# Fetches of expert weights moved to later ticks, and unit 1's first chunk of k issued behind the row maxima

## The chip, the cores and the metric

One core of a Trainium2 chip runs the whole program. The metric is the device time of one execution in microseconds, the median of the runs shown; lower is better. Beside it stands one profiled execution, from which all rows here are read; times in rows count from the start of its span.

The core has a matrix engine (TensorE, PE; its weight loads are PEld), VectorE (DVE), ScalarE (ACT), GpSimd (POOL), and SyncE (SP), which here only issues DMAs. DMAs issued by SP run on queue q1, those issued by POOL on queue q0; both share 16 DMA engines.

## The reference

The input is x of shape (8, 512, 128). Three layers follow one another, each added to its input:

```
x = x + 0.5 * ffn(layernorm(x))
x = x + attn(layernorm(x))        # attention over dilated segments, 16 heads of 8
x = x + 0.5 * ffn(layernorm(x))
```

Each ffn is a convolution of width 3, attention with 16 heads of 8 over 512 positions, a layernorm, and eight experts whose outputs are weighted by a softmax gate:

```
probs = softmax(x @ gate_w + gate_b)
h = relu(einsum("bsd,edf->bsef", x, w1) + b1)      # w1: 8 x 128 x 512
y = einsum("bsef,efd->bsed", h, w2) + b2           # w2: 8 x 512 x 128
x = layernorm(x + einsum("bse,bsed->bsd", probs, y))
```

All of it is in float32.

## The kernel before

The two ffn layers on eight batches make 16 **units** (u.n = 0 to 15); unit n of the first eight is followed later by a "mid" step, the dilated attention. A unit is spread over about 190 **ticks** in a loop of 64 ticks per iteration (`TICKS`). Five programs, one per engine, walk the same ticks; the table `AT` says at which tick T of a unit each step stands, with T negative while the unit before it is in its first 64 ticks. So tick t of iteration 0 is tick T = t of unit 0 and T = t - 64 of unit 1. Even and odd ticks make rounds of two. Each engine works strictly in this order and waits on semaphores.

Attention goes twice over the scores. In ticks 0 to 62 TensorE makes scores for the row maxima (L1056, into score or hid_y) and DVE takes the maxima (negmax, L881). POOL splits them into two parts (nm_parts, L575), TensorE turns them (L1141), ACT evicts them to `m_rows` (L687), and SP writes them by a DMA into rows of Qp (L469), once for each of four groups, at ticks 20, 36, 52 and 68. From tick 24 (`P2_AT`) TensorE makes scores for the probs (L1076), ACT takes their exponential (L704, L707), and TensorE sums with V into ctx_ps (L1208). The scores for the probs of group g need the `m_rows` of group g.

q and k of a unit are split into parts, written to DRAM (q_parts_dram, k_parts_dram, L453) and read back in another layout into Qp and Kp (L461), in two chunks for the maxima and two for the probs. `LOADS_AT` and, for unit 0, `FIRST_LOADS_AT` say at which tick each chunk is loaded: a key is the tick, the value is (0 for q or 1 for k, 0 for the maxima or 1 for the probs, chunk). A chunk's load waits until the parts have landed in DRAM. All these DMAs are on SP's queue, in the order of the ticks. Unit 1's first chunk for the maxima is 2 x 240 KB each for q and k.

The expert weights are 16 arrays of 256 KB (w1 and w2 of eight experts). POOL fetches each by a DMA (`load_expert`, L527) into one of four slots of gate_b128 (`GATE_RING`); ACT rounds it to its high part (L652), POOL subtracts that for the low part (L563). This pair is called a split here. Four fetches stand in the set-up, the other twelve wait for the split that frees their slot. Before, split k stands at tick 4k of iteration 0, and the fetch of array k + 4 one tick behind it, at ticks 1 to 45. TensorE needs the first eight splits for unit 0's first expert at tick 112, and all 16 from tick 118 on.

POOL also normalises f_xn of unit 1 (L349 at tick 19.5, L357 at tick 23.5 of iteration 0), which TensorE turns at tick 27.5 (L1097). At tick 28 the program puts 12 extra matmuls (L1050) ahead of the scores to keep the clock up.

Of the kernel before, what the change touches and what calls it, by code (L numbers as in the profile page):

```python
# [15 lines left out]
E, FF = 8, 512  # L16
# [29 lines left out]
TICKS = 64  # L46
# [3 lines left out]
RING = 4  # L50
GATE_RING = 4
MID_FIRST = 3
CLOCK_FILL = {k: 12 if k == 14 else 1 if k % 2 == 0 else 0 for k in range(14, 56)}
SECOND_LOAD_AT = -27
BUSY = (20, 5, 5)
# [39 lines left out]
def macaron(nc, x, Wq, bq, Wk, bk, Wv, bv, Wo, bo, conv_w, conv_b, wqkv, bqkv, wo, bo2, ln1_g, ln1_b,  # L95
            gate_w, gate_b, w1, b1, w2, b2, ln2_g, ln2_b, out):
    with ExitStack() as ctx:
# [131 lines left out]
        def chunks(tile):  # L229
# [20 lines left out]
                             for n in range(UNITS)]  # L250
                            + [(TICKS * n + at, g, n, NM_FREE[g]) for at, g in NM_AT.items() for n in range(UNITS)]
                            + [(TICKS * (b + MID_FIRST) + AT[op], op, b, free) for op, free in MID_FREE.items()
                               for b in range(B)], key=lambda use: use[0])
# [3 lines left out]
        def in_iteration(i0, back):  # L257
            if isinstance(back, tuple):
                return MID_FIRST <= i0 - back[1] < MID_FIRST + B
            return 0 <= i0 - back <= LAST_UNIT  # L260
# [12 lines left out]
        def walk(i, parity, i0, unit_tick, mid_tick=None):  # L273


            for t in (h / 2 if h % 2 else h // 2 for h in range(2 * TICKS)):
                for back in (0, -1):
                    if mid_tick and in_iteration(i0, ("mid", back)):
                        mid_tick(t + TICKS * back, Unit(i - back - MID_FIRST, parity), t, i, i0)
                for back in (2, 1, 0, -1):  # L280
# [94 lines left out]
        def chunks_of(n):  # L375

            return LOAD_CHUNKS if n else FIRST_CHUNKS

        def qk_bank(n, k):

            return misc[:] if n else score2[:, k, :]

        SPLIT_EVERY = TICKS // (2 * E)


        FIRST_LOADS_AT = {-19: (0, 0, 0), -16: (1, 0, 0), -7: (0, 0, 1), -6: (1, 0, 1),
                          1: (0, 1, 0), 2: (1, 1, 0), 25: (0, 1, 1), 26: (1, 1, 1)}
        LOADS_AT = {-19: (0, 0, 0), -16: (1, 0, 0), -7: (0, 1, 0), -6: (1, 1, 0),
                    1: (0, 0, 1), 2: (1, 0, 1), 25: (0, 1, 1), 26: (1, 1, 1)}

# [4 lines left out]
        def _(sp):  # L395
# [47 lines left out]
            def tick(T, u, t, i, i0):  # L443

                for k, at in ((0, u.at["f_qs"]), (1, u.at["f_ks"])):
                    if T == at:
                        for use in s["pack_in"]:
                            for chunk_in in use:
                                wait_sp(chunk_in, u.count(CHUNK_LOADS, 0))
                        for part, written in enumerate(("f_p1", "f_p2")):  # L450
                            wait_sp(s[written], u.count(2, k + 1))
                            for run in RUNS[k][part]:
                                sp.dma_start(dram[k][run].rearrange("d h q -> h d q"),  # L453
                                             parts[k][:, part, :].bitcast(F32)).then_inc(s["parts_out"][k], 16)
                if T in LOADS_AT:
                    k, use, chunk = (LOADS_AT if u.n else FIRST_LOADS_AT)[T]
                    lo, hi = chunks_of(u.n)[use][chunk]
                    wait_sp(s["parts_out"][k], u.count(48, 48))
                    wait_sp(s[("a_s1", "a_s2")[use]], (u.n - 1) * 32 + TC * hi)
                    for half, at in enumerate(DATA_AT[use]):  # L460
                        sp.dma_start((Qp, Kp)[k][at:at + PRODUCT_ROWS, lo:hi, :].bitcast(F32)  # L461
                                     .rearrange("p i q -> p (i q)"),
                                     dram[k][:, :, PAIRS * half + lo:PAIRS * half + hi, :]
                                     .rearrange("a d i q -> (a d) (i q)")).then_inc(s["pack_in"][use][chunk], 16)

                if T - 1 in NM_AT:
                    g = NM_AT[T - 1]
                    wait_sp(s["a_mr"], u.count(4, g + 1))
                    sp.dma_start(Qp[MAX_ROW:MAX_ROW + MAX_ROWS, 2 * g:2 * g + 2, :].bitcast(F32), m_rows[:])\  # L469
                        .then_inc(s["a_m_in"], 16)  # L470

                if T == u.at["gate_out"]:
                    wait_sp(s["c_prTs"], u.count(1, 1))
                    wait_sp(s["y_gated"], u.count(8, 0))
                    sp.dma_start(gate_dram.rearrange("e (c t) -> c e t", c=TC), gateT).then_inc(s["gate_out"], 16)
                for e in range(E):
                    if T == (u.at["gate_in"] if e < GATE_RING else u.at["experts"] + DOWN_LAG + 7 + 8 * (e - GATE_RING)):
                        if e == 0:
                            wait_sp(s["gate_out"], u.count(16, 16))
                            if i0 < 2:  # L480
                                sp.wait_ge(s["set_wl"], 2 * E)
                        if e >= GATE_RING:
                            wait_sp(s["y_gated"], u.count(8, e - GATE_RING + 1))
                        sp.dma_start(gate_b128[:, e % GATE_RING, :], gate_dram[e].partition_broadcast(128))\
                            .then_inc(s["gate_in"][e % GATE_RING], 16)

                for n in (u.n, 1):
                    if n > 1 and T == u.at["f_load"] or n == 1 and u.n == 0 and T == SECOND_LOAD_AT:
                        wait_sp(s["f_xT"], n)
                        wait_sp(s["m_stored"], (n - B + 1) * 16)  # L490
                        sp.dma_start(chunks(f_xn), stream_in(n)).then_inc(s["f_in"], 16)
                if T == u.at["e_load"]:
                    wait_sp(s["m_stored"], min(u.n, B) * 16)
                    wait_sp(s["e_stored"], (u.n - B) * 16)
                    sp.dma_start(chunks(resid), stream_in(u.n)).then_inc(s["e_in"], 16)
                if T == u.at["e_store"] and u.n >= B:
                    wait_sp(s["e_x"], u.count(1, 1))
                    sp.dma_start(rows_of(out, u.n % B), chunks(resid)).then_inc(s["e_stored"], 16)
# [11 lines left out]
        def _(pool):  # L510
# [9 lines left out]
            def load_expert(k):  # L520
                src = w1[k] if k < E else w2[k - E].rearrange("(f p) d -> p f d", p=128)
                dst, loaded, _ = staged(k)
                if k >= E:
                    dst = dst.rearrange("p (f d) -> p f d", f=FC)
                if k >= GATE_RING:
                    pool.wait_ge(s["set_wl"], k + 1 - GATE_RING)
                pool.dma_start(dst, src).then_inc(loaded, 16)  # L527
# [28 lines left out]

            def tick(T, u, t, i, i0):

                if i0 == 0 and T == t and t % SPLIT_EVERY == 0:
                    k = t // SPLIT_EVERY  # L560
                    high, low = split_of(k)
                    pool.wait_ge(s["set_wh"], k + 1)
                    pool.tensor_tensor(low, staged(k)[0], high.bitcast(F32), ALU.subtract).then_inc(s["set_wl"], 1)  # L563
                if i0 == 0 and T == t and t % SPLIT_EVERY == 1 and t // SPLIT_EVERY + GATE_RING < 2 * E:
                    load_expert(t // SPLIT_EVERY + GATE_RING)
                if T == u.at["f_rs"]:
                    inv_std("f", u.n)
                    if i0 < 0:
# [66 lines left out]
        def _(act):  # L635
# [9 lines left out]

            def tick(T, u, t, i, i0):

                if i0 == 0 and T == t and t % SPLIT_EVERY == 0:
                    k = t // SPLIT_EVERY
                    src, loaded, value = staged(k)  # L650
                    act.wait_ge(loaded, value)
                    act.activation(split_of(k)[0], src, ACT.Copy).then_inc(s["set_wh"], 1)  # L652

                if T == u.at["f_xh"]:
                    wait(act, s["f_xT"], u.count(1, 1))
                    wait(act, s["f_conv"], u.count(1, 0))
                    if in_iteration(i0, ("mid", 0)):
                        wait(act, s["m_v"], i - MID_FIRST + 1)
                    wait(act, s["pads_zero"], 2)
# [38 lines left out]
                if P2_AT <= T < P2_AT + 64 and (T - P2_AT) % 2 == 0:  # L698
                    k = (T - P2_AT) // 2
# [25 lines left out]
                if T == u.at["prTs"]:  # L725
                    wait(act, s["c_prT"], u.count(1, 1))
                    wait(act, s["gate_out"], u.count(16, 0))
                    wait(act, s["m_x"], min(i - MID_FIRST + 1, B))
                    act.activation(gateT, misc[0:TC * E, 0:128], ACT.Copy).then_inc(s["c_prTs"], 1)
# [13 lines left out]
            def mid(T, b, t, i, i0):  # L743
                if T == AT["m_xh"]:
                    wait(act, s["m_xT"], b.count(1, 1))
                    wait(act, s["f_conv"], b.n + MID_FIRST + 1)
                    act.activation(mxh, misc[:], ACT.Copy).then_inc(s["m_xh"], 1)
# [262 lines left out]
        def _(pe):  # L1010
# [36 lines left out]
            def keep_clock(k):  # L1047

                for _ in range(CLOCK_FILL[k]):
                    pe.matmul(banks_for_max(k)[:, 0, 0:3 * D], cwh[:, 0, :], cwh[:].rearrange("p j o -> p (j o)"),  # L1050
# [39 lines left out]
            def tick(T, u, t, i, i0):  # L1090
# [89 lines left out]
                if 0 <= T < 64 and T % 2 == 0:  # L1180
# [3 lines left out]
                    ready_for_max(u.n, T // 2)  # L1184
                    if 32 * u.n + T // 2 in CLOCK_FILL:
                        keep_clock(32 * u.n + T // 2)
# [100 lines left out]
```

## Time and profile before

| | |
|---|---|
| median of 3 runs | 1558.36 us (1557.6 to 1561.07) |
| profiled execution | 1559.22 us |
| its span | 1557.5 us |
| TensorE busy | 1502.6 us (96%) |
| VectorE busy | 1160.8 us (75%) |
| ScalarE busy | 1121.3 us (72%) |
| GpSimd busy | 1014.9 us (65%) |
| moved on q1 / on q0 | 124.19 MB / 4.20 MB |
| chain that ended last | PE 84%, DVE 8%, issue 3%, SP's queue, DMA, ACT and POOL 1% each |

Most of the span TensorE has no pause, so busy shares over the whole span say little about a change in the first 100 us. There the rows of the timeline are to be read: each names, in brackets, how long its engine sat idle before it and what ended that. The clock granted to TensorE has two levels here, 1.00 (2.4 GHz) and 0.50 (1.2 GHz); windows that hold both show a value between.

### The profile page before, as it was taken

The page shows a single profiled execution, that of the slowest core. Times are in us where ns is not written, and L with a number is a line of the kernel's source. Part 1 is how long each engine was busy: PE and PEld are TensorE (multiplying, and loading weights), DVE is VectorE, ACT ScalarE, POOL GpSimd, SP SyncE. Part 2 cuts the span into 40 slices and gives each one's busy share as a digit, 9 for nine tenths or more (in the row PEclk, how much of TensorE's full clock was granted, in tenths as well). Part 3 has the DMA queues.
Part 4 walks back from the last instruction along what each step waited for, and adds up shares of the span by engine and source line. Part 5 has one row for each costly group of instructions (what it writes and reads, how often), then busy time and mean ns, then how long its engine had stood idle before and what let it go on. Part 6 is the DMA issues. An engine that isn't in the chain of part 4 may idle for free.

```text
span 1557.5 us, 26116 instructions
## 1 busy us (share of the span) xinstructions
PE 1502.6 (96%) x8318; PEld 832.5 (53%) x8318; DVE 1160.8 (75%) x1834; ACT 1121.3 (72%) x1636; POOL 1014.9 (65%) x978
## 2 busy tenths in 40 slices
PE   4888999999999999999999999999999999999997
PEld 3433555555555555555555555555555555555476
DVE  3767677878778787777877778777777777767486
ACT  2466777677776777777677777777777777777776
POOL 3521668767686776868767686776757677667343
PEclk7799999999999999999999999999999999999999
DMA  7433333152332514233142331514323251521111
GB/s 177 119 92 86 96 87 85 49 140 53 81 91 56 130 42 105 74 88 91 49 131 61 81 92 45 141 48 116 83 75 98 69 117 43 142 51 36 41 43 33
DMA packets 75309, 130.06 MB, mean 84 GB/s; under 512 B 10613, under 2 KB 39206, under 8 KB 70566
## 3 DMA queue, kind: packets, MB, share of 16 engines
q1 hardware_dynamic: 73894, 124.19, 31.2%
q0 software_dynamic: 1280, 4.20, 1.0%
q8 instruction: 69, 1.13, 0.3%
q14 instruction: 66, 0.54, 0.1%
HBM read 97.42 MB, written 29.62 MB: 82 GB/s over the span
## 4 chain that ended last, share of the span: by engine, by line
PE 84%; DVE 8%; issue 3%; SPq 1%; DMA 1%; ACT 1%; POOL 1%; DVEq 0%; ACTq 0%; POOLq 0%
PE hid_y L1013 16%; PE ctx_ps L1208 14%; PE hid_y L1017 13%; PE hid_y L1014 13%; PE score L1056 12%; DVE negmax L881 3%; PE misc L1013 2%; PE score L1076 1%; PE misc L1148 1%; DVE x1n L349 1%; PE score L1013 1%; PE misc L1105 1%; PE misc L1164 1%; PE misc L1141 1%; PE misc L1014 1%
## 5 line engine op out<-in xcount | busy, mean ns | idle before, releaser
L881 DVE TENSOR_REDUCE negmax<-score 128x2 f32<-128x1024 f32 x484 | 590.5, 1220 | 239.4 <-PE score L1056 239.4
L592 POOL TENSOR_TENSOR hidl<-hid,hidh 128x512 fp32r<-128x512 f32 x456 | 584.4, 1293 | 258.1 <-DVE hidh L838 140.8
L711 ACT ACTIVATE probs<-score 128x1024 f32<-128x1024 f32 x468 | 479.5, 1024 | 108.7 <-PE score L1076 108.5
L740 ACT ACTIVATE hid<-hid_y,cols 128x512 f32<-128x512 f32 x484 | 330.9, 684 | 161.9 <-PE hid_y L1017 154.2
L1208 PE MATMUL ctx_ps<-probs,V 128*18 128x512 f32 x2048 | 271.5, 602 | 3.2 <-DVE ctxT L888 3.2
L1056 PE MATMUL score<-Kp,Qp 24*128 24x512 f32 x968 | 244.9, 500 | 23.8 <-DMA Kp<-k_parts_dram 16.1
L1076 PE MATMUL score<-Qp,Kp 32*128 32x512 f32 (+1 forms) x1024 | 265.9, 499 | 0.0
L1013 PE MATMUL hid_y<-x1h,w1h 128*128 128x512 f32 x484 | 236.2, 488 | 1.5 <-DVE negmax L881 1.3
L369 POOL TENSOR_TENSOR yacc<-yacc,gated 128x512 f32<-128x512 f32 x127 | 170.6, 1343 | 61.8 <-DVE gated L854 61.8
L737 ACT ACTIVATE hidh<-hid_y,cols 128x512 fp32r<-128x512 f32 x256 | 174.7, 682 | 34.4 <-PE hid_y L1017 31.9
L1056 PEld LDWEIGHTS score<-Kp,Qp 24*128 24x128 f32 x968 | 90.5, 183 | 197.4 <-issue 138.2
L1013 PE MATMUL hid_y<-hidh,w2h 128*128 128x512 f32 x484 | 195.7, 404 | 0.0
L1014 PE MATMUL hid_y<-x1h,w1l 128*128 128x512 f32 x484 | 192.1, 397 | 0.0
L1017 PE MATMUL hid_y<-hidl,w2h 128*128 128x512 f32 x484 | 191.9, 397 | 0.0
L1017 PE MATMUL hid_y<-x1l,w1h 128*128 128x512 f32 x484 | 191.1, 395 | 0.0
L1014 PE MATMUL hid_y<-hidh,w2l 128*128 128x512 f32 x484 | 190.2, 393 | 0.0
L1013 PEld LDWEIGHTS hid_y<-x1h,w1h 128*128 128x128 f32 x484 | 91.9, 190 | 153.1 <-ACT hid L740 95.2
L1013 PEld LDWEIGHTS hid_y<-hidh,w2h 128*128 128x128 f32 x484 | 91.1, 188 | 35.7 <-POOL hidl L592 11.9
L1076 PEld LDWEIGHTS score<-Qp,Kp 32*128 32x128 f32 (+1 forms) x1024 | 98.9, 182 | 11.9 <-ACT probs L707 4.6
L1017 PEld LDWEIGHTS hid_y<-x1l,w1h 128*128 128x128 f32 x484 | 91.2, 188 | 22.2
L1017 PEld LDWEIGHTS hid_y<-hidl,w2h 128*128 128x128 f32 x484 | 90.9, 188 | 22.2
L838 DVE CAST hidh<-hid 128x512 fp32r<-128x512 f32 x228 | 102.1, 448 | 0.0
(203 smaller groups left out, 1828.4 us busy)
## 6 DMA issues: line engine op xcount, KB each, us to landing
gate_b<-gate_dram SPq DMA_DIRECT2D x128, 256.0 KB, 3.6
q_parts_dram<-q_parts SPq DMA_DIRECT2D x48, 256.0 KB, 3.0
k_parts_dram<-k_parts SPq DMA_DIRECT2D x48, 256.0 KB, 3.1
Qp<-q_parts_dram SPq DMA_DIRECT2D x64, 192.0 KB
Kp<-k_parts_dram SPq DMA_DIRECT2D x64, 192.0 KB
Qp<-q_parts_dram SPq DMA_DIRECT2D x30, 240.0 KB
Kp<-k_parts_dram SPq DMA_DIRECT2D x30, 240.0 KB
Qp<-q_parts_dram SPq DMA_DIRECT2D x30, 144.0 KB
```

The source lines that it names most:

```text
L369: eng.tensor_tensor(ya[:], ya[:], gated[:], ALU.add).then_inc(s["y_acc"], 1)
L592: pool.tensor_tensor(hidl[:, n % RING, :], hid[:, n % 2, :], hidh[:, n % RING, :].bitcast(F32), ALU.subtract).then_inc(s["h_lo"], 1)
L711: act.activation(probs[:, n % 2, 2 * j:2 * j + 2, :], score2[:], ACT.Exp, scale=SCALE)\
L737: act.activation(hidh[:, n % RING, :], hid_bank(u, n)[:], ACT.Relu, bias=col(n))\
L740: act.activation(hid[:, n % 2, :], hid_bank(u, n), ACT.Relu, bias=col(n))\
L881: dve.tensor_reduce(negmax[:, g % 2, :, k % 8], banks_for_max(u.count(32, k))[:], AX.X, ALU.max, negate=True).then_inc(s["a_max"], 1)
L1013: pe.matmul(dst, hi, rhi, start=start, stop=False)
L1014: pe.matmul(dst, lo, rhi, start=False, stop=False)
L1017: return pe.matmul(dst, hi, rlo, start=False, stop=stop)
L1056: last = pe.matmul(banks_for_max(32 * n + k)[:, half, :], Qp[first:end, pair, qc * 128:(qc + 1) * 128], Kp[first:end, pair, :], start=True ...
L1076: last = pe.matmul(score2[:, half, :], Kp[first:end, 2 * g + j, kc * 128:(kc + 1) * 128], Qp[first:end, 2 * g + j, :], start=True, stop=True)
L1208: last = pe.matmul(ctx_ps[32 * j:32 * j + 2 * VC, :], V[p][:, kc, HG * half + 2 * bank + pair, VC * place:VC * place + 2 * VC], probs[:, n ...
```

## The change

The diff does two things.

First, splits 4 to 15 stand at ticks 28, 32, ... 72 instead of 16, 20, ... 60, and each fetch of arrays 4 to 15 stands 12 ticks ahead of its split, at ticks 16, 20, ... 60, instead of 1, 5, ... 45. Splits 0 to 3 stay at ticks 0, 4, 8 and 12. Where a split and a fetch share a tick the split stands first.

Second, unit 1 gets a table of its own for its loads. Its only difference to that of the later units is that k's first chunk for the maxima stands at tick -11 instead of -16, eight ticks behind q's (-19). In iteration 0 that is tick 53 instead of 48, so behind the `m_rows` of the third group at tick 52.

```diff
+SPLITS_FROM = 28
...
-        SPLIT_EVERY = TICKS // (2 * E)
+        SPLIT_AT = [4 * k for k in range(GATE_RING)] + [SPLITS_FROM + 4 * k for k in range(2 * E - GATE_RING)]
+        FETCH_AT = {SPLIT_AT[k] - 12: k for k in range(GATE_RING, 2 * E)}
...
+        SECOND_LOADS_AT = {-19: (0, 0, 0), -11: (1, 0, 0), -7: (0, 1, 0), -6: (1, 1, 0),
+                           1: (0, 0, 1), 2: (1, 0, 1), 25: (0, 1, 1), 26: (1, 1, 1)}
         LOADS_AT = {-19: (0, 0, 0), -16: (1, 0, 0), -7: (0, 1, 0), -6: (1, 1, 0),
                     1: (0, 0, 1), 2: (1, 0, 1), 25: (0, 1, 1), 26: (1, 1, 1)}
...
-                if T in LOADS_AT:
-                    k, use, chunk = (LOADS_AT if u.n else FIRST_LOADS_AT)[T]
+                loads = (FIRST_LOADS_AT, SECOND_LOADS_AT)[u.n] if u.n < 2 else LOADS_AT
+                if T in loads:
+                    k, use, chunk = loads[T]
...
-                if i0 == 0 and T == t and t % SPLIT_EVERY == 0:
-                    k = t // SPLIT_EVERY
+                if u.n == 0 and T in SPLIT_AT:
+                    k = SPLIT_AT.index(T)
                     high, low = split_of(k)
...
-                if i0 == 0 and T == t and t % SPLIT_EVERY == 1 and t // SPLIT_EVERY + GATE_RING < 2 * E:
-                    load_expert(t // SPLIT_EVERY + GATE_RING)
+                if u.n == 0 and T in FETCH_AT:
+                    load_expert(FETCH_AT[T])
...
-                if i0 == 0 and T == t and t % SPLIT_EVERY == 0:
-                    k = t // SPLIT_EVERY
+                if u.n == 0 and T in SPLIT_AT:
+                    k = SPLIT_AT.index(T)
                     src, loaded, value = staged(k)
```

The line numbers of the new kernel are up to five higher.

On POOL, before, from the last of the first four splits to the end of unit 1's f_xn (w1l is a split, gate_b a fetch):

```order
L563 TENSOR_TENSOR w1l<-gate_b,w1h 128x512
L527 DMA gate_b<-in_L_ffn_w 128x512
L575 CAST nm_parts<-negmax 128x2x8
L577 TENSOR_TENSOR nm_parts<-negmax,nm_parts 128x2x8
L563 TENSOR_TENSOR w1l<-gate_b,w1h 128x512
L527 DMA gate_b<-in_L_ffn_w 128x4x128
L553 TENSOR_TENSOR f_ve<-f_mv,eps_t 128x4
L555 TENSOR_TENSOR f_ve<-f_ve,minus_half 128x4
L349 TENSOR_TENSOR f_xn<-f_xn,f_mv 128x512
L563 TENSOR_TENSOR w1l<-gate_b,w1h 128x512
L527 DMA gate_b<-in_L_ffn_w 128x4x128
L357 TENSOR_TENSOR f_xn<-f_xn,f_ve 128x512
```

The same place on POOL now:

```order
L568 TENSOR_TENSOR w1l<-gate_b,w1h 128x512 x4
L580 CAST nm_parts<-negmax 128x2x8
L582 TENSOR_TENSOR nm_parts<-negmax,nm_parts 128x2x8
L532 DMA gate_b<-in_L_ffn_w 128x512
L558 TENSOR_TENSOR f_ve<-f_mv,eps_t 128x4
L560 TENSOR_TENSOR f_ve<-f_ve,minus_half 128x4
L350 TENSOR_TENSOR f_xn<-f_xn,f_mv 128x512
L532 DMA gate_b<-in_L_ffn_w 128x512
L358 TENSOR_TENSOR f_xn<-f_xn,f_ve 128x512
```

The first four splits follow one another with no fetch between them, and up to f_xn only two fetches stand where two splits and two fetches stood.

On SP, before, from the second group's row maxima to the first loads for unit 1's probs (24x2560 is unit 1's first chunk for the maxima, m_rows in the fifth row that of the third group):

```order
L469 DMA Qp<-m_rows 4x8x128
L453 DMA q_parts_dram<-q_parts 16x8x512 x3
L453 DMA k_parts_dram<-k_parts 16x8x512 x3
L461 DMA Qp<-q_parts_dram 24x2560 x2
L461 DMA Kp<-k_parts_dram 24x2560 x2
L469 DMA Qp<-m_rows 4x8x128
L461 DMA Qp<-q_parts_dram 24x2048 x2
```

The same place on SP now:

```order
L474 DMA Qp<-m_rows 4x8x128
L457 DMA q_parts_dram<-q_parts 16x8x512 x3
L457 DMA k_parts_dram<-k_parts 16x8x512 x3
L466 DMA Qp<-q_parts_dram 24x2560 x2
L474 DMA Qp<-m_rows 4x8x128
L466 DMA Kp<-k_parts_dram 24x2560 x2
L466 DMA Qp<-q_parts_dram 24x2048 x2
```

The third group's m_rows and k's chunk have changed places. On ACT the splits move with those on POOL; TensorE's and VectorE's orders are unchanged.

## Rows read from the trace of the kernel before

**Rows 1.** Windows by stage: stretch, length, engines' busy us, granted clock, DMA share, GB/s

```profile
280.00:1557.50 1277.50, 1259.94 (x6992) 707.34 (x6990) 971.73 (x1554) 948.05 (x1355) 874.96 (x818) 1.00 0.30 79
```

**Rows 2.** Timeline of TensorE, 34 to 97 us: start, length, operation, idle before

```profile
34.69 0.79 PE L1056 MATMUL score<-Kp,Qp 24*128 24x512 f32 x2 [16.13 <-DMA Kp<-k_parts_dram]
...
49.40 0.79 PE L1076 MATMUL score<-Qp,Kp 32*128 32x512 f32 x2
...
50.91 1.28 PE L1076 MATMUL score<-Qp,Kp 32*128 32x512 f32 x2
53.51 1.09 PE L1097 MATMUL misc<-ident,f_xn 128*128 128x128 f32 x4 [1.32 <-POOL f_xn L357]
...
88.82 0.79 PE L1056 MATMUL score<-Kp,Qp 24*128 24x512 f32 x2 [4.83 <-DMA Qp<-m_rows]
...
89.55 1.91 PE L1208 MATMUL ctx_ps<-probs,V 128*18 128x512 f32 x8
...
94.31 1.05 PE L1208 MATMUL ctx_ps<-probs,V 128*18 128x512 f32 x8
...
96.81 0.50 PE L1056 MATMUL score<-Kp,Qp 24*128 24x512 f32 x2
```

**Rows 3.** Chain of waits, 17 to 36 us: start, length, what

```profile
22.82 5.07 DMA k_parts_dram<-k_parts
...
28.36 6.20 DMA Kp<-k_parts_dram
```

**Rows 4.** DMA queues, 21.3 to 34.7 us: packets, MB, share; issues with median landing

```profile
q1 hardware_dynamic: 1039, 2.36, 63.6%
q0 software_dynamic: 320, 1.05, 32.6%
...
gate_b<-in_L_ffn_w POOLq DMA_DIRECT2D x4, 256.0 KB, 6.2
```

**Rows 5.** Windows of 2 us, columns as in rows 1

```profile
24.00:26.00 2.00, 0.00 (x0) 0.00 (x0) 0.00 (x0) 0.24 (x1) 1.68 (x3) 0.50 0.95 348
...
46.00:48.00 2.00, 0.65 (x2) 0.14 (x2) 1.86 (x8) 1.18 (x3) 1.60 (x4) 0.50 0.04 12
...
86.00:88.00 2.00, 0.00 (x0) 0.00 (x0) 0.00 (x0) 0.00 (x0) 0.49 (x1) 0.59 0.75 160
```

**Rows 6.** Timeline of POOL, 49 to 54 us

```profile
49.91 1.27 POOL L563 TENSOR_TENSOR w1l<-gate_b,w1h 128x512 fp32r<-128x512 f32 x1
51.47 0.81 POOL L527 DMA_DIRECT2D gate_b<-in_L_ffn_w  x1 [0.29 <-POOL w1l L563]
52.31 1.05 POOL L357 TENSOR_TENSOR f_xn<-f_xn,f_ve 128x512 f32<-128x512 f32 x1
```

**Rows 7.** Timeline of SP's DMA issues, 46 to 82 us

```profile
46.25 0.73 SPq L469 DMA_DIRECT2D Qp<-m_rows  x1
...
80.24 1.07 SPq L461 DMA_DIRECT2D Kp<-k_parts_dram  x2
81.69 0.68 SPq L469 DMA_DIRECT2D Qp<-m_rows  x1
```

**Rows 8.** Chain of waits, 0 to 190 us

```profile
81.69 6.99 DMA Qp<-m_rows
...
146.71 0.72 PE hid_y L1013
```

**Rows 9.** DMA queue of SP, 81.7 to 88.8 us

```profile
q1 hardware_dynamic: 206, 1.06, 73.7%
```

**Rows 10.** DMA packets, 47.5 to 48.0 us: the 16 KB of m_rows

```profile
DMA packets 36, 0.02 MB, mean 33 GB/s; under 512 B 4, under 2 KB 36, under 8 KB 36
```

**Rows 11.** Timeline of ACT behind tick 64

```profile
99.30 0.60 ACT L704 ACTIVATE probs<-score 128x512 f32<-128x512 f32 x1 [0.77 <-PE score L1076]
```

**Rows 12.** ACT's part of a split: ns min/median/max, first and last start

```profile
L652 ACT ACTIVATE w1h<-gate_b x8: 612/624/631, 19.0 to 55.1; 128x512 fp32r<-128x512 f32 x8
```

**Rows 13.** The page's DMA issues: count, KB each, median us to landing

```profile
k_parts_dram<-k_parts SPq DMA_DIRECT2D x48, 256.0 KB, 3.1
```

## The prediction

> **What bounds the kernel now.** I read the windows by stage first, then TensorE's timeline with the idle time ahead of each row, then the chain of waits, and last the DMA queues of the two stretches in which a DMA ends a wait. From 280 us on TensorE is busy 1259.94 of 1277.50 us [rows 1]: a delay or a gain at the start moves the end by as much, and nothing in this change touches that part. The start is another matter. TensorE waits 16.13 us for unit 0's first chunk of k, 1.32 us for the normalised rows of unit 1 (f_xn, from POOL), and 4.83 us for the row maxima of the third group (m_rows) [rows 2]. These three waits are what the change can reach.
>
> **The first chunk of k (removed: four fetches beside it).** The chain runs through two DMAs: the third of unit 0's k_parts writes, 5.07 us, then, after its landing, the load of Kp, 6.20 us [rows 3]. Between 21.3 and 34.7 us the queue of the fetches (q0) took 32.6% of the 16 engines' time, q1 with all the rest 63.6%: together the engines were full [rows 4]. The change takes the four fetches of that stretch (1.05 MB) out and issues nothing in their place. Priced by share that gives 0.326 x 13.4 = 4.4 us; priced by bytes at the best rate a window here reached, 348 GB/s [rows 5], 1.05 MB is 3.0 us. I take 4.0, nearer to the share, because the engines were busy on packets of both queues the whole way. The later loads of this chain keep their cover: by 46 to 48 us they have drained (DMA share 0.04) [rows 5], before the first scores for probs at 49.40 [rows 2], and both ends move forward together.
>
> **POOL's splits before f_xn (moved behind it).** POOL now runs a split of 1.27 us at 49.91 in front of the last step of f_xn, which ends at 52.31 + 1.05 = 53.36 [rows 6]. In the new order two splits leave this place and only the fetch issues (0.8 us each) stay. Taking only the later split with the 0.29 us behind it gives 53.36 - 1.56 = 51.8, before TensorE is ready at 50.91 + 1.28 = 52.19 [rows 2]. So the whole 1.3 us of the wait goes; next late is TensorE itself.
>
> **m_rows in front of k's chunk (SP's order).** SP issues unit 1's k chunk (two DMAs of 240 KB) at 80.24 and m_rows at 81.69, behind it in the same queue [rows 7]. m_rows takes 6.99 us to land [rows 8]. With nothing ahead, the same 16 KB issued at 46.25 [rows 7] had moved before 48.0 [rows 10]. In the new order only q's chunk is ahead. In the stretch of that landing q1 moved 1.06 MB in 7.1 us, 149 GB/s [rows 9]: k's 0.49 MB is 3.3 us of it; at 348 GB/s it would be 1.4 us, and no more than the wait of 4.83 can go. I take 3.3, so TensorE resumes near 85.5 where it resumed at 88.82, with 1.5 us of the wait left behind q's chunk. SP's own order adds no wait: m_rows still follows ACT's eviction, and k's chunk has its data in DRAM by then.
>
> The fetches are now beside this. Before, one stood at tick 45; now they stand at ticks 44, 48, 52, 56 and 60, and the one of tick 48 issues just ahead of m_rows. A fetch is 256 KB, at the 254 GB/s of the first stretch (1.05 + 2.36 MB in 13.4 us, [rows 4]) 1.0 us of the engines. Packets of q0 and q1 ran side by side there rather than one queue after the other, so I let it cost m_rows between nothing and 1.0 us and take nothing, since the remainder in front of it is q1's own.
> The Trainium skill (DMA: Bandwidth & Descriptors, section on queues, rings and completion order) says each DMA engine goes round the queue rows with work and drains a whole packet of descriptors before it switches; by that rule m_rows would give up one turn to the fetch, up to that 1.0 us, and the sum below would be 8.5 instead of 9.5. The trace agrees with the sharing; no row here shows the length of a turn.
>
> **The clock after that wait.** The granted clock of 86 to 88 us is 0.59 [rows 5], so 2.4 GHz fell to 1.2 in the idle time, and the work after 88.82 ran slow: the ctx group took 1.91 us there and 1.05 at 94.31 [rows 2]. If the idle time is 1.5 instead of 4.83 us I expect no fall. What that gives lies between the 0.86 of that one group and 2.7, half of the 5.5 us from 88.82 to 94.31 if all of it were bound by the clock; the rounds there also wait for ACT's probs, so I take 0.9. If the fall stays, 0. The first rise of the clock may shift against the work by some tenths either way; I take nothing.
>
> **What is moved and costs nothing.** ACT's splits of 0.62 us [rows 12] at ticks 16, 20, 24 go in effect to ticks 64, 68, 72; in ticks 28 to 60 as many stand as before. At 99.30, after tick 64, ACT idles 0.77 us for TensorE before a round's probs [rows 11], which hides one; if that cover is gone, 3 x 0.62 = 1.9 us. POOL has no other work of its own there. TensorE reads the last split at unit 0's first expert, 146.71 [rows 8], 50 us after tick 64. A fetch on POOL waits for the split that frees its slot, and that split stands ahead of it on POOL in any case.
> Unit 1's k chunk is issued some 2 us later. TensorE needs it at tick 64, 96.81 before [rows 2]; with the wait 3.3 and the slow clock 0.9 shorter that is 92.6. Before, it had landed by 88.7 (m_rows, behind it, landed then); one or two fetches more make 89.7 to 90.7. Spare: about 2 us, price nothing.
>
> **Sum.** 4.0 + 1.3 + 3.3 + 0.9 = 9.5 us. The profiled execution took 1559.2, 0.9 above the median of the runs, so 1549.7 for it and **1548.8** for the median.
>
> **Rivals.**
> *The moved fetches take the place of the wait* (0.17). Five fetches from tick 44 to 60 are 1.3 MB, 5 us of full engines, just where q's and k's chunks and m_rows are in flight. If m_rows lands as late as now, its wait and the slow clock stay and only 4.0 + 1.3 remain: 1553.1. For it: in that stretch q1 was slower (149 GB/s) than at the start. Against: most of these fetches are issued after m_rows.
> *The loads run at their unshared times* (0.12). A k_parts write lands in 3.1 us in the median of the run [rows 13]. With the same for the load of Kp, the first term is 5.07 + 6.20 - 6.2 = 5.1; with all of 4.8, the 1.3 and the 0.9 it is 12.1: 1546.3. Against: the queue q1 alone took nearly two thirds of the first stretch.
> The Trainium skill (same page, section on the anatomy of one DMA) gives 2.0 us plus the bytes over 436 KB per us for a DMA of POOL's kind; as an estimate from it, 256 KB would be 2.6 us and the chunk of 192 KB 2.45, a first term of 6.2 and 1545.2. The fetches of that stretch, 6.2 us each in company [rows 4], don't bear it out there, and no row shows that load alone.
> *The first load doesn't get faster* (0.05). If Kp's load is held by its own few long rows rather than by the fetches, 4.0 goes; and with m_rows held by the fetches 1.3 is left: 1557.1, no change.
> *Unit 1's k chunk comes too late* (0.03). Now issued behind m_rows and beside the fetches of ticks 48 to 60, it would hold TensorE at tick 64. It costs from a landing at 92.6 on, a microsecond each; the gain of 9.5 is gone at 102, some 20 us after its issue, and slower by 0.2% needs 105: then 1562. The longest landing in these rows is 6.99 us.
>
> **How the numbers follow.** Forecast 0.63. With all terms at the upper ends (5.1, 1.3, 4.8, 2.7) the sum gives 1544.5; with the lower ones (3.0, 1.3, 1.4, 0) 1552.7; the range takes in the first rival's 1553.1 too: 1544.5 to 1553.5. A change of 0.2% (3.1 us) is about what a measurement of this kernel can tell from none. Faster by more: 0.63 + 0.17 + 0.12 = 0.92; within: 0.05; slower: 0.03.
>
> **What would show it.** First score row near 30.7 instead of 34.69, and the q0 row gone between 21 and 34 us; transposes of f_xn without a wait on POOL; m_rows' DMA at some 3.7 us in the chain and the idle time before tick 56 at 1.5; granted clock 1.00 through that stretch; no wait for Kp at tick 64; ACT's splits at ticks 64 to 72 without idle TensorE behind them. Wrong, if the first score comes at 33 or later, if m_rows still takes 6 us, or if Kp is a releaser in unit 1.

## The result and the profile after

| | before | after |
|---|---|---|
| median | 1558.8 us (1555.52 to 1561.17, 16 runs) | 1551.45 us (1549.36 to 1558.59, 16 runs) |
| ratio | | 0.9958, interval 0.9947 to 0.9968 |
| span of the profiled execution | 1557.5 us | 1548.8 us |

The kernel got faster by 7.35 us by the medians and by 8.7 us between the two profiled executions; 9.5 had been forecast. The time lies within the range, but not all of the terms behind it came out as forecast. The timeline of TensorE after, with the idle time before a row in brackets (the rows that answer to [rows 2]):

```profile
29.44 0.79 PE L1061 MATMUL score<-Kp,Qp 24*128 24x512 f32 x2 [10.73 <-DMA Kp<-k_parts_dram]
...
46.87 1.11 PE L1102 MATMUL misc<-ident,f_xn 128*128 128x128 f32 x4
47.63 3.52 PE L1055 MATMUL score<-cwh 128*128 128x384 f32 x12
...
78.36 0.79 PE L1061 MATMUL score<-Kp,Qp 24*128 24x512 f32 x2 [1.94 <-DMA Qp<-m_rows]
...
84.72 1.91 PE L1213 MATMUL ctx_ps<-probs,V 128*18 128x512 f32 x8
...
87.86 0.50 PE L1061 MATMUL score<-Kp,Qp 24*128 24x512 f32 x2
```

The first score comes 5.25 us earlier, the transposes of f_xn (L1102) no longer wait, and the wait for m_rows of the third group is 1.94 us, not 4.83. Tick 64 stands at 87.86 where it stood at 96.81. But from 78.36 on the work is slow: ctx still takes 1.91 us at 84.72, where it takes 1.05 at the higher clock [rows 2]. The windows (stretch, length, busy us of PE, PEld, DVE, ACT, POOL, granted clock, DMA share, GB/s) show why:

```profile
76.00:88.00 12.00, 10.06 (x46) 4.11 (x45) 6.79 (x8) 6.61 (x14) 4.63 (x5) 0.57 0.79 166
88.00:94.00 6.00, 6.00 (x35) 2.21 (x35) 4.35 (x5) 4.90 (x12) 2.97 (x4) 1.00 0.52 137
```

A granted clock of 0.57 over 12 us means that TensorE ran at 1.2 GHz for most of them. From tick 56 to tick 64 it took 87.86 - 78.36 = 9.50 us, more than the 96.81 - 88.82 = 7.99 of before, although the wait ahead was shorter.

The chain of waits after (start, length; it answers to [rows 3] and [rows 8]), and q1 in the stretch of [rows 4], where no row of q0 is left:

```profile
22.73 3.58 DMA k_parts_dram<-k_parts
...
26.79 2.52 DMA Kp<-k_parts_dram
...
74.12 4.11 DMA Qp<-m_rows
```

```profile
q1 hardware_dynamic: 1088, 2.92, 79.1%
```

The write of k_parts lands in 3.58 us instead of 5.07 and the load of Kp in 2.52 instead of 6.20. m_rows takes 4.11 instead of 6.99. The last is with k's chunk behind it, as the order of SP shows, and with a fetch of POOL issued 1.6 us ahead of it:

```profile
74.12 0.69 SPq L474 DMA_DIRECT2D Qp<-m_rows  x1
75.01 0.73 SPq L466 DMA_DIRECT2D Kp<-k_parts_dram  x2
```

```profile
72.54 0.77 POOL L532 DMA_DIRECT2D gate_b<-in_L_ffn_w  x1
```

Step by step the 8.7 us are: 5.25 to the first score; 1.39 more to the transposes of f_xn (53.51 to 46.87 in all); 0.93 more by the start of the wait for m_rows (88.82 - 4.83 = 83.99 to 78.36 - 1.94 = 76.42), most of it because the 12 extra matmuls take 3.52 us where they took 4.19: the clock now rises while they run; 2.89 of that wait; then 1.51 lost to tick 64, and 0.25 in the rest of the span.

### The profile page after: what moved, and what is told of

It is laid out like the page before. It is cut to its first block, busy times and chain, and to the rows that moved or that the text cites. A ratio compares the mean times of both kernels' runs of the same rounds, so it can differ in the third digit from the quotient of the medians.

```text
span 1548.8 us, 26116 instructions
## 1 busy us (share of the span) xinstructions
PE 1503.9 (97%) x8318; PEld 833.1 (54%) x8318; DVE 1160.9 (75%) x1834; ACT 1122.0 (72%) x1636; POOL 1015.4 (66%) x978
## 4 chain that ended last, share of the span: by engine, by line
PE 86%; DVE 8%; issue 2%; SPq 1%; ACT 1%; DMA 1%; POOL 0%; DVEq 0%; ACTq 0%; POOLq 0%
PE hid_y L1018 16%; PE ctx_ps L1213 15%; PE hid_y L1022 13%; PE hid_y L1019 13%; PE score L1061 12%; DVE negmax L886 3%; PE misc L1018 2%; PE score L1081 1%; PE misc L1153 1%; DVE x1n L350 1%; PE score L1018 1%; PE misc L1110 1%; PE misc L1169 1%; PE misc L1146 1%; PE misc L1022 1%
```

## The experiments

All but the second start from the changed kernel. The questions were whether the terms are what I took them for, what is left of the wait for m_rows, and what the clock costs.

**The fetches alone.**

```diff
-        SECOND_LOADS_AT = {-19: (0, 0, 0), -11: (1, 0, 0), -7: (0, 1, 0), -6: (1, 1, 0),
+        SECOND_LOADS_AT = {-19: (0, 0, 0), -16: (1, 0, 0), -7: (0, 1, 0), -6: (1, 1, 0),
```

> The changed kernel with unit 1's k chunk put back to tick -16, so the fetches and splits alone are moved. Theory (the terms add, and the order on SP's queue is what shortened the wait for m_rows): first score near 29.4 us and no wait for f_xn, as in the changed kernel; the wait for m_rows back at 4.8 us or more; some 2.9 us slower than the changed kernel, 1554.3. Rival (the fetches' new places shortened that wait): it stays near 1.9 us and the time near 1551.5.

Measured: 1553.92 us, ratio to before 0.9970 (0.9957 to 0.9983). Its timeline of TensorE:

```profile
30.04 0.80 PE L1061 MATMUL score<-Kp,Qp 24*128 24x512 f32 x2 [10.63 <-DMA Kp<-k_parts_dram]
...
83.14 0.80 PE L1061 MATMUL score<-Kp,Qp 24*128 24x512 f32 x2 [5.69 <-DMA Qp<-m_rows]
```

The early first score belongs to the fetches; without the new order on SP the wait for m_rows is even longer than before, 5.69 us. As the theory had it.

**The k chunk alone**, in the kernel before:

```diff
+        SECOND_LOADS_AT = {-19: (0, 0, 0), -11: (1, 0, 0), -7: (0, 1, 0), -6: (1, 1, 0),
+                           1: (0, 0, 1), 2: (1, 0, 1), 25: (0, 1, 1), 26: (1, 1, 1)}
...
-                if T in LOADS_AT:
-                    k, use, chunk = (LOADS_AT if u.n else FIRST_LOADS_AT)[T]
+                loads = (FIRST_LOADS_AT, SECOND_LOADS_AT)[u.n] if u.n < 2 else LOADS_AT
+                if T in loads:
+                    k, use, chunk = loads[T]
```

> The kernel before with only unit 1's k chunk moved to tick -11. Theory: first score at 34.7 and the wait of 1.3 us for f_xn as before; the wait for m_rows falls from 4.8 to about 2 us; 1556 to 1557, 1.5 to 2.9 us faster than before, by whether the clock still falls in the shorter wait. Rival (order makes nothing): 1558.8 and a wait of 4.8.

Measured: 1551.96 us, ratio 0.9969 (0.9956 to 0.9981), more than expected. TensorE:

```profile
33.71 0.79 PE L1059 MATMUL score<-Kp,Qp 24*128 24x512 f32 x2 [14.25 <-DMA Kp<-k_parts_dram]
...
52.54 1.09 PE L1100 MATMUL misc<-ident,f_xn 128*128 128x128 f32 x4 [1.33 <-POOL f_xn L357]
...
84.91 0.50 PE L1059 MATMUL score<-Kp,Qp 24*128 24x512 f32 x2 [1.65 <-DMA Qp<-m_rows]
...
86.68 0.79 PE L1059 MATMUL hid_y<-Kp,Qp 24*128 24x512 f32 x2
```

The waits are as expected: 1.33 for f_xn, 1.65 for m_rows. The first scores after the wait take 0.50 us, so the clock had not yet fallen when work resumed. It fell about a microsecond later (the scores at 86.68 take 0.79) and was back at 1.00 from 90 us on. By the ratios each part alone gains 0.3% and both together 0.42%. But each of these is known only to about 0.1%, and the profiled spans are 4.0 us (1553.5), 4.9 us (1552.6) and 8.7 us shorter than before: there the parts add, so that they don't is not shown. What differs most between the profiles behind tick 56 is the clock.

**The four early fetches put back.**

```diff
-        FETCH_AT = {SPLIT_AT[k] - 12: k for k in range(GATE_RING, 2 * E)}
+        FETCH_AT = {4 * (k - GATE_RING) + 1 if k < 2 * GATE_RING else SPLIT_AT[k] - 12: k for k in range(GATE_RING, 2 * E)}
```

> The changed kernel with the fetches of arrays 4 to 7 back at ticks 1, 5, 9 and 13; their splits stay at ticks 28 to 40. Theory (these four DMAs shared the engines with unit 0's k): first score back at 34 to 34.7 us, no wait for f_xn, 5.2 us slower than the changed kernel, 1556.7. Rival (the splits or POOL's order brought the early score): first score stays near 29.4 and the time at 1551.5.

Measured: 1558.75 us (1552.43 to 1566.75), ratio 1.0005 (0.9987 to 1.0022). TensorE:

```profile
34.76 0.79 PE L1061 MATMUL score<-Kp,Qp 24*128 24x512 f32 x2 [16.36 <-DMA Kp<-k_parts_dram]
...
52.19 1.11 PE L1102 MATMUL misc<-ident,f_xn 128*128 128x128 f32 x4
...
84.60 0.79 PE L1061 MATMUL score<-Kp,Qp 24*128 24x512 f32 x2 [2.63 <-DMA Qp<-m_rows]
```

The first score is back at 34.76 and f_xn stays without a wait: the first term is those four DMAs beside unit 0's k, and the second is the splits that no longer stand in front of f_xn. As a time the run says little, since its executions spread over 14 us.

**Extra matmuls in the wait.**

```diff
-CLOCK_FILL = {k: 12 if k == 14 else 1 if k % 2 == 0 else 0 for k in range(14, 56)}
+CLOCK_FILL = {k: 12 if k in (14, 28) else 1 if k % 2 == 0 else 0 for k in range(14, 56)}
```

> The changed kernel with 12 extra matmuls instead of 1 ahead of the scores of tick 56, where TensorE waits for m_rows; they work while it would be idle. Theory (the clock that fell in that wait costs more than the wait): granted clock 1.00 through 75 to 90 us, ticks 56 to 64 in 7 us instead of 9.5, some 2.5 us faster than the changed kernel, 1549. Rival (the matmuls take what they save, or the clock falls all the same): 1551.5 or slower.

Measured: 1556.53 us, ratio 0.9987 (0.9977 to 0.9996), so slower than the changed kernel. TensorE, the chain, and a window behind it:

```profile
77.29 2.35 PE L1055 MATMUL score<-cwh 128*128 128x384 f32 x12
79.93 0.50 PE L1061 MATMUL score<-Kp,Qp 24*128 24x512 f32 x2 [0.29 <-DMA Qp<-m_rows]
...
95.73 0.79 PE L1061 MATMUL score<-Kp,Qp 24*128 24x512 f32 x2 [2.56 <-DMA Qp<-m_rows]
```

```profile
90.14 5.55 DMA Qp<-m_rows
```

```profile
94.00:116.00 22.00, 20.27 (x81) 6.58 (x81) 12.19 (x17) 10.54 (x20) 4.99 (x7) 0.50 0.11 25
```

At tick 56 it did what it should: the scores behind the matmuls take 0.50 us, the time at the higher clock. But 16 us later TensorE waits again, at tick 72, for the fourth group's m_rows, which takes 5.55 us to land; the clock falls there, and the 22 us behind run at half speed. The theory was right on the first wait and missed the second; the time is on the rival's side, though not for the rival's reasons.

**Fetches 11 to 15 away from the third group's m_rows.**

```diff
+        SPLIT_AT[11:] = [88, 90, 92, 94, 100]
-        FETCH_AT = {SPLIT_AT[k] - 12: k for k in range(GATE_RING, 2 * E)}
+        FETCH_AT = {SPLIT_AT[k] - 12: k for k in range(GATE_RING, 11)}
+        FETCH_AT.update({70: 11, 72: 12, 74: 13, 76: 14, 89: 15})
```

> The changed kernel with the fetches of arrays 11 to 15 moved from ticks 44 to 60 to ticks 70 to 89, so none stands beside m_rows of the third group or beside unit 1's first chunks. Theory (what is left of the wait for m_rows is q's chunk, ahead in the same queue): m_rows still takes 4 us to land and the wait is near 1.9 us; 1551. Rival (it is the fetches beside it): landing near 3 us, a wait under 1, and with the clock kept 1548 to 1549.

Measured: 1556.61 us, ratio 0.9997 (0.9988 to 1.0007). TensorE, POOL, and the window behind:

```profile
77.72 0.50 PE L1063 MATMUL score<-Kp,Qp 24*128 24x512 f32 x2
...
94.49 0.79 PE L1063 MATMUL score<-Kp,Qp 24*128 24x512 f32 x2 [3.83 <-DMA Qp<-m_rows]
...
117.47 0.50 PE L1063 MATMUL score<-Kp,Qp 24*128 24x512 f32 x2
```

```profile
85.97 2.99 POOL L534 DMA_DIRECT2D gate_b<-in_L_ffn_w  x4
```

```profile
94.00:116.00 22.00, 21.51 (x85) 6.88 (x85) 12.47 (x18) 10.87 (x21) 5.82 (x9) 0.50 0.12 28
```

Tick 56 (77.72) has no wait at all, with q's chunk where it was. So what was left of the wait for m_rows came from the fetches, and not from q's chunk alone: the rival was right on that, though its time was not reached. Whether the fetches held up m_rows itself, or q's chunk, which stands ahead of it in the queue, these runs don't separate. The gain is lost again at tick 72. POOL had nothing to wait for at ticks 70 to 76 and issued four fetches in a row at 85.97, just before the fourth group's m_rows.

**Extra matmuls at tick 56, and unit 1's second chunks behind the fourth m_rows.**

```diff
-CLOCK_FILL = {k: 12 if k == 14 else 1 if k % 2 == 0 else 0 for k in range(14, 56)}
+CLOCK_FILL = {k: 12 if k in (14, 28) else 1 if k % 2 == 0 else 0 for k in range(14, 56)}
...
-                           1: (0, 0, 1), 2: (1, 0, 1), 25: (0, 1, 1), 26: (1, 1, 1)}
+                           5: (0, 0, 1), 6: (1, 0, 1), 25: (0, 1, 1), 26: (1, 1, 1)}
```

> The 12 extra matmuls at tick 56 as in the run before, and unit 1's second chunks for the maxima (q and k) moved from ticks 65 and 66 to 69 and 70, behind the fourth group's m_rows at tick 68. Theory (in the run with the extra matmuls alone this m_rows waited behind those two chunks, the clock fell a second time, and that ate the gain): no wait at tick 72, granted clock 1.00 from about 52 us to about 140, 1549. Rival (something else holds this m_rows, or the clock falls without a wait): wait of 2 us or more at tick 72 and a long stretch at 0.50, 1556.

Measured: 1548.31 us (1547.23 to 1550.33, 5 runs), ratio 0.9943 (0.9928 to 0.9958). Ticks 56 and 72, and the windows:

```profile
78.90 0.50 PE L1061 MATMUL score<-Kp,Qp 24*128 24x512 f32 x2
...
92.42 0.49 PE L1061 MATMUL score<-Kp,Qp 24*128 24x512 f32 x2
```

```profile
76.00:88.00 12.00, 11.66 (x76) 5.94 (x72) 8.87 (x10) 8.05 (x17) 5.84 (x9) 1.00 0.83 181
88.00:94.00 6.00, 5.72 (x29) 2.31 (x33) 4.20 (x4) 5.36 (x12) 2.66 (x3) 1.00 0.34 87
94.00:116.00 22.00, 20.64 (x125) 7.30 (x117) 18.97 (x35) 14.17 (x28) 5.21 (x10) 1.00 0.27 58
```

Neither wait is left, and the clock is 1.00 from 76 to 116 us. The theory had it at 1.00 to about 140; it fell once more, to 0.50 from 120 to 122 us. The kernel is clearly faster than that of the fourth run. By the medians it is 3.1 us ahead of the changed kernel as well, but there the intervals still overlap (0.9947 to 0.9958), so that gain is likely and not shown.

**Both moves without extra matmuls.** The edits are those of the fifth run and the second hunk of the sixth.

> The changed kernel with both moves, fetches 11 to 15 to ticks 70 to 89 and unit 1's second chunks for the maxima to ticks 69 and 70, without extra matmuls. Theory (waits behind DMAs, and the clock that falls in them, are all that separates the runs): one wait of at most 1.9 us at tick 56, none at 72, a slow stretch no longer than in the changed kernel; 1548 to 1551 with the runs closer together. Rival: as the changed kernel, 1551.5 with runs up to 1558.

Measured: 1556.57 us, ratio 0.9994 (0.9984 to 1.0005): the rival's side. TensorE and POOL:

```profile
76.85 0.49 PE L1063 MATMUL score<-Kp,Qp 24*128 24x512 f32 x2
...
92.10 0.79 PE L1063 MATMUL score<-Kp,Qp 24*128 24x512 f32 x2 [2.29 <-DMA Qp<-m_rows]
```

```profile
85.09 2.99 POOL L534 DMA_DIRECT2D gate_b<-in_L_ffn_w  x4
```

Tick 56 (76.85) again has no wait. With the second chunks out of the way the wait at tick 72 is still 2.29 us; what is left just ahead of it are the four fetches in a row.

**The changed kernel again.** No edit.

> The changed kernel again, for a second profiled execution and more times. Theory (what differs between executions of one kernel is how long the clock stays low after a wait): first score and the waits within some tenths of the first profile, the slow stretch behind tick 56 of another length. Rival (the DMAs themselves differ): first score or the wait for m_rows moves by 1 us or more.

Measured: 1551.4 us, ratio 0.9959 (0.9941 to 0.9977), as the first time. TensorE, the chain, and a window of this second profile:

```profile
30.02 0.80 PE L1061 MATMUL score<-Kp,Qp 24*128 24x512 f32 x2 [11.16 <-DMA Kp<-k_parts_dram]
...
39.09 0.79 PE L1061 MATMUL score<-Kp,Qp 24*128 24x512 f32 x2 [0.52 <-DMA Kp<-k_parts_dram]
...
80.28 0.79 PE L1061 MATMUL score<-Kp,Qp 24*128 24x512 f32 x2 [3.38 <-DMA Qp<-m_rows]
```

```profile
74.59 5.55 DMA Qp<-m_rows
```

```profile
76.00:88.00 12.00, 8.62 (x47) 3.71 (x47) 6.70 (x8) 6.46 (x13) 4.53 (x6) 0.72 0.79 164
```

Both vary from one execution to the next: the wait was 3.38 us here and 1.94 in the first profile, and the clock over the same window 0.72 and 0.57. The longer wait came with the shorter time at 1.2 GHz, and the spans agree within 0.3 us (1548.5 and 1548.8). So neither theory nor rival alone.

**Unit 1's second chunks alone behind the fourth m_rows.** The edit is the second hunk of the sixth run.

> The changed kernel with only unit 1's second chunks for the maxima moved from ticks 65 and 66 to 69 and 70; no extra matmuls. Theory (two places where the clock can fall, the wait of tick 56 and that of tick 72; this removes the second): wait and slow stretch behind tick 56 as in the changed kernel, no wait at tick 72; median 1551 and no execution above 1555. Rival (these chunks only hurt when TensorE comes early): 1551.5 with executions up to 1558 as before.

Measured: 1549.88 us (1548.63 to 1562.33), ratio 0.9952 (0.9926 to 0.9979). One wait is left, at tick 56, and the profile has none at tick 72:

```profile
78.87 0.79 PE L1061 MATMUL score<-Kp,Qp 24*128 24x512 f32 x2 [1.76 <-DMA Qp<-m_rows]
```

The interval overlaps that of the changed kernel, and one execution still took 1562. Inconclusive as to the gain; that no execution would lie above 1555 is refuted.

**Extra matmuls at tick 72 of the fifth run's kernel.**

```diff
-CLOCK_FILL = {k: 12 if k == 14 else 1 if k % 2 == 0 else 0 for k in range(14, 56)}
+CLOCK_FILL = {k: 20 if k == 36 else 12 if k == 14 else 1 if k % 2 == 0 else 0 for k in range(14, 56)}
```

> The kernel with fetches 11 to 15 moved behind, which waited 3.8 us at tick 72 and then ran 24 us at half the clock, with 20 extra matmuls ahead of the scores of tick 72. Theory (the low clock, not the wait, is what cost): scores of tick 72 at the same time, some 94.5 us, granted clock 1.00 there, and the stretch from tick 72 to tick 96 in 22 us instead of 28; 1550. Rival (the wait and the late data behind it cost): 1556.6.

Measured: 1553.43 us, ratio 0.9961 (0.9944 to 0.9977), 3.2 us faster than without them. TensorE:

```profile
90.16 3.76 PE L1057 MATMUL score<-cwh 128*128 128x384 f32 x20
94.38 0.50 PE L1063 MATMUL score<-Kp,Qp 24*128 24x512 f32 x2 [0.45 <-DMA Qp<-m_rows]
...
109.79 0.49 PE L1063 MATMUL score<-Kp,Qp 24*128 24x512 f32 x2
...
114.05 2.08 PE L1155 MATMUL misc<-ctxT,woT 128*128 128x512 f32 x2 [2.28 <-DVE xl L956]
```

Tick 72 starts at the same time as in the fifth run (94.38 and 94.49), so the wait for the data is unchanged. The same work up to tick 92 then takes 109.79 - 94.38 = 15.4 us, where it took 117.47 - 94.49 = 23.0. That is the price of the low clock by itself: 7.6 us, with the arrival of the data held equal. Part of it is lost again in a wait of 2.28 us for DVE at 114 us, behind which the clock falls once more (0.50 from 116 to 120 us), so the end gained less.

**Fetches 11 to 15 where POOL has to wait.** The seventh run's kernel with other ticks:

```diff
-        SPLIT_AT[11:] = [88, 90, 92, 94, 100]
+        SPLIT_AT[11:] = [92, 93, 104, 106, 108]
...
-        FETCH_AT.update({70: 11, 72: 12, 74: 13, 76: 14, 89: 15})
+        FETCH_AT.update({78: 11, 79: 12, 94: 13, 95: 14, 96: 15})
```

> The kernel with both moves, but the fetches 11 to 15 at ticks 78, 79, 94, 95 and 96 (splits at 92 to 108), behind steps for which POOL has to wait, since at ticks 70 to 76 it ran ahead and issued four of them in a row just before the fourth group's m_rows. Theory (those four DMAs beside m_rows made the wait of 2.3 us at tick 72): no wait at ticks 56 and 72, granted clock 1.00 from about 51 to 118 us, 1547. Rival (the chunks of unit 1 alone fill the queue): wait at tick 72 stays, 1556.

Measured: 1546.72 us (1545.23 to 1547.62, 5 runs), ratio 0.9914 (0.9884 to 0.9943), the lowest median of all. TensorE, POOL and the windows:

```profile
77.80 0.49 PE L1063 MATMUL score<-Kp,Qp 24*128 24x512 f32 x2
...
90.69 0.50 PE L1063 MATMUL score<-Kp,Qp 24*128 24x512 f32 x2
```

```profile
98.57 1.52 POOL L534 DMA_DIRECT2D gate_b<-in_L_ffn_w  x2
```

```profile
76.00:88.00 12.00, 11.24 (x76) 4.42 (x68) 9.67 (x11) 8.72 (x18) 1.71 (x3) 1.00 0.50 109
88.00:94.00 6.00, 6.00 (x36) 2.05 (x34) 4.35 (x5) 4.11 (x9) 0.00 (x0) 1.00 0.50 117
94.00:116.00 22.00, 19.89 (x113) 7.00 (x113) 19.80 (x35) 15.49 (x31) 10.61 (x16) 1.00 0.33 80
116.00:124.00 8.00, 7.61 (x34) 3.77 (x34) 4.86 (x6) 3.91 (x7) 1.15 (x2) 0.79 0.22 69
```

Ticks 56 (77.80) and 72 (90.69) have no wait, no extra matmuls are needed, and the clock is 1.00 from 76 to 116 us. Against the seventh run only the places of these fetches and of their splits differ, and the median is 9.85 us lower: four fetches in a row just ahead of the fourth m_rows cost it the wait at tick 72 and the low clock behind that. Here too the clock fell once more, at about 118 us, with no wait for a DMA ahead of it: the last wait, 0.85 us for DVE, had ended at 116.16.

## Why the prediction came out as it did

- **The first chunk of k**: forecast 4.0 us, bounds 3.0 to 5.1; measured 5.25. The cause was right (the third run takes it back), the size too small. I priced the fetches by their share of the engines; the two DMAs came down to 3.58 and 2.52 us, nearer to unshared landings, the rival with 0.12 and a first term of 5.1. The estimates worked out from the Trainium skill (DMA: Bandwidth & Descriptors, section on the anatomy of one DMA) were 2.6 and 2.45 us, by a formula for DMAs of POOL's kind, where these two are SP's: the load comes near its estimate, with 2.52 us from the issue of the second of its two DMAs, and the write in DRAM does not.
- **f_xn**: forecast 1.3; measured 1.39 between the first score and the transposes, no wait. Right.
- **The order of m_rows and k's chunk**: forecast 3.3 of the 4.83 us; measured 2.89 in one profile and 4.83 - 3.38 = 1.45 in the other. The order is what shortened it (first and second run). The step that failed is "I let it cost m_rows between nothing and 1.0 us and take nothing, since the remainder in front of it is q1's own". The remainder was the fetches: with them away it is gone (fifth and seventh run). In the seventh run m_rows was issued at 74.61 us and TensorE went on at 76.85 without a wait, so it took at most 2.24 us; in the second profile of the changed kernel, issued at 74.59 behind the same chunk of q, it took 5.55. So the fetches cost 1.9 to 3.4 us of wait, beyond my bound of 1.0. I also took the kernel before as free of them there: its fetch of tick 45, issued at 77.27, landed only 8.1 us later, and in the second run, where 1.65 us of the wait were left, the same fetch was still under way beside m_rows (issued at 76.53, 8.0 us to land). The rule of the Trainium skill weighed there (DMA: Bandwidth & Descriptors, section on queues, rings and completion order), that each DMA engine goes round its queue rows, spoke for a cost, and the sum with it was 8.5; the runs agree with its direction, and the cost was larger than one fetch's share.
- **The clock**: forecast a gain of 0.9, with the sentence "If the idle time is 1.5 instead of 4.83 us I expect no fall". The idle time was 1.94 us, the clock fell in it, and the stretch to tick 64 took 1.51 us more than before, where the worst case of the prediction was no gain. This step failed in sign, 2.4 us of the sum. The tenth run shows that such a fall can cost 7.6 us by itself.
- **The moved splits, and unit 1's k chunk behind m_rows**: forecast at nothing; neither profile of the changed kernel has a wait of TensorE for Kp at tick 64 or for a split. Right. The cover of unit 0's second chunk was thinner than I said: in the second profile TensorE waited 0.52 us for it at 39.09.
- **The first rise of the clock**: taken at nothing ("some tenths either way"); it came while the 12 extra matmuls ran (3.52 us for them) and most of a gain of 0.93 us before tick 56 is due to it.

That the time fell within the range rests in part on errors of opposite sign: 1.3 us too little at the start and 0.9 on the first rise of the clock, 2.4 too much on the clock behind the wait and 0.4 on the order.

What stays open: some executions of the changed kernel took 1557 to 1564 us, and none of these was profiled. The profiles of the fourth, fifth and seventh run show a wait at tick 72 with a long low clock behind it, which would fit that time. The granted clock over the whole span fits too: 0.972 to 0.979 in the four long executions, 0.982 to 0.985 in the others. That the wait at tick 72 is what happened there is argued and not shown, and the ninth run, with unit 1's second chunks behind the fourth m_rows, still had one execution of 1562.33 us.

## What to carry to other kernels

When a DMA that TensorE waits for is freed of what stands ahead of it, look at once for the next small DMA of that kind: here, when the wait at tick 56 was gone, one appeared at tick 72 (fourth, fifth and seventh run). Price a transfer that is moved away by where it lands, on every queue, and remember that an engine with nothing to wait for issues it ahead of its tick: a fetch belongs behind a step that the engine has to wait for. A wait of 2 us on TensorE is priced with the clock that may fall in it, not by its length.

## What the hardware showed that was not expected

The granted clock fell in waits of 1.76 us (ninth run) and 1.94 us, and in others of 2.29, 2.56 and 3.83. Behind one of 1.65 us (second run) it had not fallen when work resumed, and fell a microsecond later among scores and ctx. In the eleventh run it fell at about 118 us, 1.8 us behind a wait of only 0.85 us, while TensorE was busy, and stayed at 0.50 to 121 us; the sixth run shows the same at 119 us. So no length of a single wait tells the falls of these runs apart. How long it then stayed low had little to do with the wait: 12 us at a mean of 0.57 behind 1.94 us, 0.72 behind 3.38, and all of the 22 us from 94 to 116 in two runs, although TensorE was busy for 20.27 and 21.51 of them with scores and ctx. So being busy with that work did not bring 2.4 GHz back there, and the same kernel ran at either level in the same place in different executions.
